# Two batches of x and the query weight loaded first, queries projected in two batch halves around the first keys

## The diff under test

The loads go out as x of batches 0 and 1, query weight, x of batches 2 and 3, key weight, key chunk; before, x of all four, key weight, key chunk, query weight. The queries are projected in two halves of two batches (256 columns a product): the first half ahead of the keys, the second behind them, with the turning of batches 2 and 3 between the first and the second block of the keys. The table's sums go ahead of the turning of batch 1, into other banks, and ScalarE and VectorE take their work in the matching order. The keeping-warm products behind batch 1 are 8 instead of 5.

```diff
--- before.py
+++ after.py
@@ -173,7 +173,8 @@
         banks = [ps[:, 0], ps[:, 1], ps[:, 2], ps[:, 3], pk[:], pv[:], po[:, 0], po[:, 1]]
 
         gate_total = pv[:, 0:E]
-        listed = ps[:, 2]
+        listed = pv[:]
+        placed = pk[0:NJ, 0:1]
 
         def logits_of(b):
             return (po[:, 0] if b == B - 1 else ps[:, 0])[:, b * E:(b + 1) * E]
@@ -226,7 +227,7 @@
         SPLITS = ((wv_s, 1, in_wv), (sv_s, 3, in_sv), (wo_s, 2, in_wo), (sq_s, 1, in_sq), (sk_s, 0, in_sk), (so_s, 1, in_so))
 
 
-        TURN_BANKS = [[6, 7, 5, 3], [4, 4, 0, 7], [5, 4, 1, 2], [4] * 4, [7, 2, 3, 1]]
+        TURN_BANKS = [[6, 7, 6, 7], [4, 4, 0, 7], [5, 4, 1, 2], [4] * 4, [7, 2, 3, 1]]
         V2_BANKS = [3, 0, 1, 4]
         CROSS_BANKS = [5, 4, 1, 2]
 
@@ -295,11 +296,13 @@
 
         @block.sync
         def _(sp):
-            for b in range(B):
+            for b in range(2):
+                sp.dma_start(x_s[:, b], x[b]).then_inc(in_x[b], 16)
+            sp.dma_start(wq_s, wq.rearrange("(k p) n -> p k n", p=P)).then_inc(in_wq, 16)
+            for b in range(2, B):
                 sp.dma_start(x_s[:, b], x[b]).then_inc(in_x[b], 16)
             sp.dma_start(wk_s, wk.rearrange("(k p) n -> p k n", p=P)).then_inc(in_wk, 16)
             sp.dma_start(ctx_s[:], ctx_t[FIRST]).then_inc(ctx_in, 16)
-            sp.dma_start(wq_s, wq.rearrange("(k p) n -> p k n", p=P)).then_inc(in_wq, 16)
             sp.dma_start(bo_b[:], bo.partition_broadcast(P)).then_inc(in_bo, 16)
             for dst, w, landed in ((wv_s, wv, in_wv), (sv_s, sv, in_sv), (wo_s, wo, in_wo)):
                 sp.dma_start(dst, w.rearrange("(k p) n -> p k n", p=P)).then_inc(landed, 16)
@@ -574,13 +577,13 @@
             normed_first(0)
             normed_first(1)
             transposed(0, 0)
+            transposed(0, 1)
+            query_split(0)
+            query_split(1)
             normed_first(2)
-            transposed(0, 1)
-            split_chunk(0)
             transposed(0, 2)
             transposed(0, 3)
-            query_split(0)
-            query_split(1)
+            split_chunk(0)
             act.dma_start(bv_b[:], bv.partition_broadcast(P)).then_inc(in_bv, 16)
             last = last_chunk(act)
             prev = chunk_before_last(act)
@@ -842,22 +845,17 @@
             dve.wait_ge(in_mask, 32)
             link(v.tensor_reduce(idx[:, 3:4], mask_s[:], AX.X, ALU.max))
             v.tensor_tensor(idx[:, 7:8], idx[:, 3:4], idx[:, 6:7], ALU.max).then_inc(act_ok, 1)
-            dve.wait_ge(in_x[2], 16)
-            statistics(2, True)
-            dve.wait_ge(in_x[3], 16)
-            statistics(3, True)
             dve.wait_ge(place_mm, 1)
-            link(v.tensor_copy(idx[:, 4:5], listed[0:NJ, 0:1]))
+            link(v.tensor_copy(idx[:, 4:5], placed))
             dve.wait_ge(consts, 11)
             v.tensor_scalar(pick[:], slots[:], idx[:, 4:5], idx[:, 7:8], ALU.is_equal, ALU.mult).then_inc(pick_ok, 1)
-            normed_batch(3, normed_fourth)
-            for b in range(B):
-                transposed(0, b)
+            transposed(0, 0)
             dve.wait_ge(table_mm, 1)
             n_at = 2 * (NJ + 1)
             v.tensor_copy(table[:, 0:n_at], listed[0:1, 0:n_at]).then_inc(table_ok, 1)
             for i in range(2):
                 v.tensor_scalar(table[:, n_at + i:n_at + i + 1], listed[0:1, n_at:n_at + 1], -1.0 - i, None, ALU.add).then_inc(table_ok, 1)
+            transposed(0, 1)
 
             def query_split(half):
 
@@ -883,11 +881,18 @@
                 v.tensor_tensor(kt_s[:], pk[:].rearrange("p (g k) -> p g k", g=KC),
                                 cols[:, 1].unsqueeze(2).broadcast_to([P, KC, P]), ALU.add).then_inc(k_out, 1)
 
+            query_split(0)
+            dve.wait_ge(in_x[2], 16)
+            statistics(2, True)
+            query_split(1)
+            dve.wait_ge(in_x[3], 16)
+            statistics(3, True)
+            normed_batch(3, normed_fourth)
+            transposed(0, 2)
+            transposed(0, 3)
             split_chunk(0)
             dve.wait_ge(in_cols, 16)
             k_evacuate(0)
-            query_split(0)
-            query_split(1)
             dve.wait_ge(in_bo, 16)
             for b in range(B):
                 ins = v.tensor_tensor(x_s[:, b], x_s[:, b], bo_b[:], ALU.add)
@@ -1399,21 +1404,42 @@
             keep_warm(12)
             pe.wait_ge(consts, 8)
             pe.wait_ge(act_ok, 1)
-            mm(listed[0:NJ, 0:1], tri[:], idx[:, 7:8], start=True, stop=True).then_inc(place_mm, 1)
+            mm(placed, tri[:], idx[:, 7:8], start=True, stop=True).then_inc(place_mm, 1)
             turn_batch(0, 0)
             keep_warm(2)
-            turn_batch(0, 1)
-            keep_warm(5)
-            turn_batch(0, 2)
-            turn_batch(0, 3)
             pe.wait_ge(pick_ok, 1)
             mm(listed[0:1, 0:NJ + 1], idx[:, 0:1], pick[:], start=True, stop=True)
             mm(listed[0:1, NJ + 1:2 * (NJ + 1)], idx[:, 2:3], pick[:], start=True, stop=True)
             mm(listed[0:1, 2 * (NJ + 1):2 * (NJ + 1) + 1], idx[:, 7:8], idx[:, 5:6], start=True, stop=True).then_inc(table_mm, 1)
+            turn_batch(0, 1)
+            keep_warm(8)
+
+            def query_half(half):
+
+                now = slice(half * 2 * T, (half + 1) * 2 * T)
+                for n, (w, t) in enumerate(((w_hi, tr_hi), (w_hi, tr_lo), (w_lo, tr_hi))):
+                    if n == 1:
+                        pe.wait_ge(tr_lo_ok[0], 2 * half + 2)
+                    for g in range(KC):
+                        if not half and n != 1:
+                            pe.wait_ge((wq_hi_ok, None, wq_lo_ok)[n], g // 2 + 1)
+                        for k in range(KC):
+                            ins = mm(banks[g][:, now], w[:, 2, k, g * P:(g + 1) * P], t[:, k, now], start=n == 0 and k == 0,
+                                     stop=n == 2 and k == KC - 1, skip_group_check=True)
+                        if half and n == 2:
+                            ins.then_inc(q_mm, 1)
+
+            pe.wait_ge(tr_hi_ok[0], 2)
+            query_half(0)
             pe.wait_ge(in_wk, 16)
-            for g in range(KC):
+            k_block(0, 0)
+            turn_batch(0, 2)
+            turn_batch(0, 3)
+            for g in range(1, KC):
                 ins = k_block(0, g)
             ins.then_inc(k_mm, 1)
+            pe.wait_ge(tr_hi_ok[0], B)
+            query_half(1)
             last = last_chunk(pe)
             prev = chunk_before_last(pe)
 
@@ -1484,24 +1510,6 @@
                     turn_batch(1, 0)
                 values(t)
 
-            def query_terms(w, t, g, first=False, end=False):
-
-                for k in range(KC):
-                    ins = mm(banks[g], w[:, 2, k, g * P:(g + 1) * P], t[:, k], start=first and k == 0, stop=end and k == KC - 1,
-                             skip_group_check=True)
-                return ins
-
-            pe.wait_ge(tr_hi_ok[0], B)
-            for g in range(KC):
-                pe.wait_ge(wq_hi_ok, g // 2 + 1)
-                if g == KC - 1:
-                    pe.wait_ge(tr_lo_ok[0], B)
-                query_terms(w_hi, tr_hi, g, first=True)
-            for g in range(KC):
-                query_terms(w_hi, tr_lo, g)
-            for g in range(KC):
-                pe.wait_ge(wq_lo_ok, g // 2 + 1)
-                query_terms(w_lo, tr_hi, g, end=True).then_inc(q_mm, 1)
             pe.wait_ge(att_lo_ok, 1)
             v_project(0, 0)
             v_project(0, 1)
```

## The computation

```python
x = x + _L0_xattn_ref(_layernorm(x), ctx, key_bias, mask, Wq_w, Wq_b, Wkv_w, Wkv_b, out_w, out_b)
# in it:
q = (tgt @ Wq_w.T + Wq_b)            # tgt = layernorm(x), 512 rows in all
kv = (mem @ Wkv_w.T + Wkv_b)         # mem = the context
scores = einsum('bthd,bshd->bhts', q, k * scale) + attn_bias + pad
out = (softmax(scores) @ v) @ out_w.T + out_b
```

## Where the time went without the edit

| | before |
|---|---|
| time, median of 3 runs | 453.25 us (451.96 to 453.33) |
| span of the profiled execution | 452.2 us |
| granted TensorE clock, mean | 0.989 |
| TensorE matmul busy | 439.8 us (97%) |
| VectorE busy | 366.8 us (81%) |
| ScalarE busy | 301.7 us (67%) |
| GpSimd busy | 96.5 us (21%) |
| chain that ended last | TensorE 88%, VectorE 7% |

### Its profile

The page is one execution under the profiler, slowest core; times in us unless marked ns, Lnnn a source line. Parts: engine busy times, 40 slices in busy tenths (PEclk is TensorE's granted clock), DMA queues, the critical chain, the costliest instruction groups (busy, mean ns, idle before and its releaser), DMA issues.

```text
span 452.2 us, 9887 instructions
## 1 busy us (share of the span) xinstructions
PE 439.8 (97%) x3433; PEld 364.7 (81%) x3433; DVE 366.8 (81%) x511; ACT 301.7 (67%) x622; POOL 96.5 (21%) x123
## 2 busy tenths in 40 slices
PE   8999999999998999999999999999999999999995
PEld 3888888888887789878898787878788787878795
DVE  6889777777779876768968989888989898998972
ACT  4557666666666643667274878787777878777852
POOL 7100000000000128100133240505041230505002
PEclk9999999999999999999979999999999999999998
DMA  8980000100000911700000599999999999998002
GB/s 264 389 288 25 25 23 23 23 23 23 23 26 20 364 60 72 263 19 3 1 0 1 175 387 387 384 387 387 383 324 359 354 312 353 305 385 292 27 1 93
DMA packets 43105, 82.02 MB, mean 181 GB/s; under 512 B 2632, under 2 KB 3784, under 8 KB 43080
## 3 DMA queue, kind: packets, MB, share of 16 engines
q1 hardware_dynamic: 41816, 81.09, 50.8%
q10 hardware_dynamic: 1264, 0.59, 0.5%
HBM read 80.57 MB, written 1.10 MB: 181 GB/s over the span
## 4 chain that ended last, share of the span: by engine, by line
PE 88%; DVE 7%; ACT 1%; issue 1%; DMA 1%; DVEq 0%; POOL 0%; SPq 0%
PE po L1744 19%; PE pk L1744 11%; PE pv L1744 10%; PE pk L1336 8%; PE pv L1346 6%; PE ps L1365 5%; PE ps L1445 3%; PE pv L1365 3%; PE po L1770 3%; PE ps L1490 3%; PE po L1458 2%; PE ps L1438 2%; PE po L1365 2%; PE pk L1365 1%; DMA x_s<-in_x 1%
## 5 line engine op out<-in xcount | busy, mean ns | idle before, releaser
L1272 DVE TENSOR_TENSOR w_lo<-att_w,w_hi 128x2048 fp32r<-128x2048 f32 x60 | 138.0, 2308 | 21.2 <-ACT w_hi L734 21.2
L734 ACT CAST w_hi<-att_w 128x2048 fp32r<-128x2048 f32 x60 | 115.0, 1917 | 15.5 <-PE po L1744 15.5
L517 ACT ACTIVATE big_a<-ps,negm 128x128 f32<-128x128 f32 x176 | 62.0, 393 | 0.0
L1744 PE MATMUL po<-w_hi,ht_hi 128*128 128x512 f32 (+1 forms) x128 | 50.0, 391 | 0.0
L1744 PE MATMUL po<-w_hi,ht_lo 128*128 128x512 f32 (+1 forms) x128 | 48.7, 380 | 0.0
L1744 PE MATMUL po<-w_lo,ht_hi 128*128 128x512 f32 (+1 forms) x128 | 48.6, 380 | 0.0
L1336 PE MATMUL pk<-ctx_s,att_w 128*128 128x128 f32 x352 | 42.1, 278 | 0.0
L1336 PEld LDWEIGHTS pk<-ctx_s,att_w 128*128 128x128 f32 x352 | 40.2, 192 | 1.9 <-issue 1.8
L517 ACT ACTIVATION_READ_ACCUMULATOR big_a<-ps,negm 128x1 f32 x176 | 41.0, 233 | 0.0
L937 DVE TENSOR_REDUCE mc<-ps 128x8 f32<-128x1024 f32 x22 | 26.8, 1220 | 10.0 <-PE ps L1438 9.9
L432 POOL COPY q_now<-qk 128x512 f32 x10 | 6.1, 612 | 111.1 <-PE ps L1438 111.1
(11 more groups left out here) (365 smaller groups left out, 1035.7 us busy)
## 6 DMA issues: line engine op xcount, KB each, us to landing
att_w<-in_w SPq DMA_DIRECT2D x64, 1024.0 KB, 6.9
ctx_s<-in_ctx_t SPq DMA_DIRECT2D x11, 256.0 KB, 2.6
x_s<-in_x SPq DMA_DIRECT2D x4, 256.0 KB, 4.0
att_w<-in_wk SPq DMA_DIRECT2D x1, 1024.0 KB, 7.9
att_w<-in_wq SPq DMA_DIRECT2D x1, 1024.0 KB, 10.2
att_w<-in_wv SPq DMA_DIRECT2D x1, 1024.0 KB, 12.2
att_w<-in_sv SPq DMA_DIRECT2D x1, 1024.0 KB, 16.3
att_w<-in_wo SPq DMA_DIRECT2D x1, 1024.0 KB, 16.1
```

The source lines that it names most:

```text
L517: ins = a.activation(big_a[:, h], ps[:, c, g * P:(g + 1) * P], ACT.Exp, bias=negm[:, h:h + 1], accum_out=sums[:, h:h + 1])
L734: a.copy(w_hi[:, i % SLOTS], att_w[:, i]).then_inc(hi_ok, 1)
L1272: v.tensor_tensor(w_lo[:, i % SLOTS], att_w[:, i], w_hi[:, i % SLOTS], ALU.subtract).then_inc(lo_ok, 1)
L1744: ins = mm(dst, l, r, start=start and i == 0, stop=i == len(terms) - 1, skip_group_check=True)
```

## Measured

Run time went up by 0.58%.

The change makes the kernel slower: 455.76 us, median of 6 runs (454.69 to 456.69), against 452.84 us (451.85 to 453.33, 6 runs); the ratio is 1.0058 with a 95% interval of 1.0043 to 1.0074.

A forecast was written before the change was run, and what follows sets the result against it. TensorE was taken as nearly always busy with VectorE close behind, and VectorE's late query evacuation as delaying the first scores. The sum was 453.25 + 1.7 = 454.9 us; the forecast was 454.8 us, range 452.4 to 456.4.

The forecast's parts named there:

- Slower, by VectorE and not by TensorE: Opening: VectorE's query evacuation starts near 26.4 us instead of 24.48, TensorE waits about 2 us; chance of slower 0.51.
- the prediction's step that the scores move by a little less: First scores, behind the query evacuation: they move by the same 1.9 us as that evacuation, less a little.
- No TensorE cost from halving the products: Query projection: 96 products of 256 columns replace 48 of 512, cost halving to about 0.117 us each, 5.6 us per half.
- the prediction's terms for this work: TensorE in the opening: half 0 5.7 us, keys 3.84, two turned batches about 0.8, half 1 5.6.
- The start of the query work: Opening: query weight loaded third, its first cast at about 9.4 us instead of 14.11, query work from near 10.5 us.
- the +1.7 of the sum: Whole kernel: the first scores' delay of 1.9 us, less a little, added as 1.7 us to 453.25.
- TensorE ends its queries 0.7 us sooner: End of the query products on TensorE: near 26.5 us instead of 27.24, some 0.7 us sooner.
- The way to the other side, keys that end 2.5 us sooner: Opening: keys end about 2.5 us before 20.9, VectorE keeps up, TensorE's 0.7 us is kept: 452.4 us; chance of faster 0.17.
- Nothing behind gives it back: Behind the first scores: a loop that TensorE fills recovers nothing of TensorE's wait of about 2 us.
- The size: Whole kernel: 454.8 us predicted, from a sum of 453.25 + 1.7 = 454.9.

## Afterwards

### Why the prediction was right, and where its sizes were off

**The cause: VectorE's order behind the late keys.** The changed kernel projects the first keys behind the first half of the queries, so they end at 21.70 us instead of 15.46. VectorE executes its instructions in order, and behind the key evacuation stand the bias additions (2.48 us), the value weight's low part (2.29) and the evacuation of the queries (3.7), which the first scores need. The first scores moved from 28.54 to 31.00 us, with TensorE idle for 2.05 us ahead of them. Two orders take the loss back, the first in part. With the additions done while VectorE waits for the turned batches, and nothing else changed, the kernel took 454.14 us (12 runs) against 453.07 of before on the same chip (1.0025, 1.0013 to 1.0037), where the change itself stood at 1.0058; in six other executions of it, on another chip, three at 458.3 to 459.1 us lifted the median to 456.37. With the second query half also done bank by bank it took 452.89 us against 452.56 (1.0014, 0.9994 to 1.0033). From the other side, 2.49 us of additions put on VectorE in the kernel before cost it 1.4 us (454.05 against 452.69). The Trainium skill, "Trainium Architecture — The Big Picture", section "Inside one NeuronCore", says that each engine has its own instruction stream and that engines meet only through semaphores; the trace agrees, VectorE sat idle for 2.05 us while TensorE worked on, until ScalarE's cast released it. The additions that stood behind this wait could have run in it: when three of the four were moved ahead of it, they started at 16.91 us without a wait of their own.

**Slower, by VectorE and not by TensorE: right.** The prediction put the query evacuation at 26.4 us and TensorE's wait at about 2 us; the trace has 27.14 and 2.05. The evacuation began 2.66 us later than before and the first scores 2.46, which bears out the prediction's step that the scores move by a little less.

**No TensorE cost from halving the products: right.** 16 products of 256 columns take 1.89 us, 16 of 512 took 3.73. Weight loads of 188 ns lie beside them and set no pace: 118 ns a product. From the first query product (11.34 us) to the first value product (27.28) pass 15.94 us, and the prediction's terms for this work add up to 15.94.

**The start of the query work: mis-sized for the traced execution.** The prediction put the first cast of the query weight at 9.4 us and the first query product at 10.5, and showed no working for either. They came at 10.15 and 11.34, the cast after 0.58 us of waiting for the load. From there 0.75 to 0.85 us runs through every later time: keys end 21.70 instead of 20.9, query evacuation 27.14 instead of 26.4, first scores +2.46 instead of the +1.7 of the sum. The load isn't the same in every execution: in the five other traces with this order of loads the cast started between 9.33 and 9.95 us, and in the one at 9.33, where only the wait ahead of the first scores was filled, those scores came at 30.19, which is +1.65. So the term was right for an early load and 0.8 us short for the traced one.

**TensorE ends its queries 0.7 us sooner: missed in the traced execution.** They ended at 27.37 us, 0.1 later than before (27.24), since the start was 0.8 us late. In the trace with the early load they ended at 26.56, the 0.7 us sooner. Either way the first scores waited for VectorE. Even the best order of the changed kernel, whose queries ended at 27.02, only ties with before: its first scores come at 28.43 us against 28.54.

**The way to the other side, keys that end 2.5 us sooner: it did not happen.** The keys ended at 21.70 us, and their products stood behind the first query half, with no wait for a load in front of them.

**Nothing behind gives it back: right, but clock comes on top that the prediction didn't have.** In the traced pair the second scores lost 1.14 us more, with TensorE at half its clock for about 3 us behind the wait. The stage of the experts' gate, near 235 us, seems to give 1.05 us back, but there the traced execution of before lost more clock than every other trace (mean 0.83 against 0.91 over 20 us), and its time, about 453.9 us, lay 1.1 above the median. With the wait filled by unread products the 1.14 us vanished from the trace (11.44 us from first to second scores instead of 12.59), yet the median stayed at 455.59 us. So the clock behind the wait is part of this trace's arithmetic and not shown to be part of the 2.9 us of the medians.

**The size, and some luck.** The prediction added 1.7 us to a median of three runs, 453.25 (454.95 us, from which it took 454.8); the six runs put before at 452.84, and the change cost 2.9 us, 1.2 more than it said. That its time is only 1.0 us off is due in part to the 0.4 us by which its starting point was too high.

**What is left open.** Of the medians' 2.9 us, the first scores account for 1.65 to 2.46, by when the query weight lands; the other 0.5 to 1.3 us is not traced to a cause. With the additions moved, 6 of 40 executions took 456.4 to 459.1 us at a mean clock of 0.982 to 0.990, with the wait filled and with it open, and none of them was traced; no execution of the other kernels stood so far above its kernel's median. Why this edit brings them is not shown.

### What to carry to other kernels

When a product is moved ahead of another on the busiest engine, follow the displaced one's result into the engine that evacuates it, and read in that engine's order what stands behind it: here about 9.1 us of serial work (21.81 to 30.90 us) hung on the keys. Work that needs nothing new, like a bias addition, belongs in front of a wait and not behind it. And a short last term that finishes all banks nearly together leaves the evacuation standing out behind it, where banks that finish one by one hide it.

### What the hardware showed unexpectedly

TensorE's granted clock fell to 0.50 while its row was full: from 232 to 236 us of the kernel before it was busy 4.00 of 4.00 us at 0.50. The clock fell near 231 us, and since 227.33 TensorE had run only transposes and products of 8 columns, its row showing no idle time. A busy row is no proof of a kept clock. A wait of 2.05 us in the opening let it fall in one trace; waits of 1.11 us in two others didn't.
